# Cross scores over 64 contracted rows, two heads in each 32-row slot of the attention output, and permuting transposes

**Profile.** How to read it: one execution, slowest core, us unless ns; L and a number is a source line. 1 busy time by engine, 2 the same in 40 slices (tenths; PEclk the granted TensorE clock), 3 DMA queues, 4 the chain that set the end, 5 groups by cost and what they waited for, 6 DMA issues and landing times.

```text
span 1924.1 us, 26887 instructions
## 1 busy us (share of the span) xinstructions
PE 1552.1 (81%) x9716; PEld 658.3 (34%) x9750; DVE 1206.8 (63%) x4073; ACT 800.2 (42%) x994; POOL 302.1 (16%) x373
## 2 busy tenths in 40 slices
PE   4887989887777677667878887979889898989876
PEld 2112233334354444333333323333332333333242
DVE  5977767515168687777799667767566675643041
ACT  0064436462415143232554554535454343545512
POOL 2001110111121313112112101211112111101020
PEclk8588879998978696876887997989899798999977
DMA  6102010000000001001002010010101002000000
GB/s 208 50 2 52 17 35 1 3 1 1 10 5 24 1 2 50 1 1 52 1 1 82 1 51 2 17 36 1 52 1 52 1 1 52 1 9 6 1 6 6
DMA packets 23371, 42.99 MB, mean 22 GB/s; under 512 B 5884, under 2 KB 16188, under 8 KB 22857
## 3 DMA queue, kind: packets, MB, share of 16 engines
q1 hardware_dynamic: 22664, 36.17, 6.9%
q10 hardware_dynamic: 576, 5.11, 0.7%
HBM read 30.18 MB, written 11.08 MB: 21 GB/s over the span
## 4 chain that ended last, share of the span: by engine, by line
PE 55%; DVE 25%; ACT 9%; issue 7%; POOL 2%; DMA 1%; SPq 1%; DVEq 0%; ACTq 0%; POOLq 0%
PE ps L806 7%; DVE mx L1533 7%; PE ps L788 4%; PE ps L824 4%; PE ps L701 4%; PE ps L976 3%; PE ps L987 3%; PE ps L893 3%; ACT ptc L1118 3%; PE ps L793 3%; PE ps L906 3%; PE ps L868 2%; PE ps L638 2%; DVE ps L1530 2%; PE ps L897 2%
## 5 line engine op out<-in xcount | busy, mean ns | idle before, releaser
L1060 ACT ACTIVATE pt<-ps 128x1024 f32<-128x1024 f32 x384 | 389.0, 1023 | 465.8 <-PE ps L788 275.0
L1533 DVE TENSOR_REDUCE mx<-ps 128x1 f32<-128x512 f32 x512 | 322.5, 681 | 79.4 <-PE ps L701 78.5
L701 PE MATMUL ps<-kstack,qstack 48*128 48x512 bf16 x768 | 226.3, 443 | 46.8 <-DVE mx L1533 25.9
L806 PE MATMUL ps<-pt,vs 128*16 128x512 f32 x1536 | 217.8, 641 | 0.4 <-ACT pt L1060 0.4
L1530 DVE CUSTOM_DVE_ANT_0 ps<-ps,smask 128x512 f32<-128x512 f32 x256 | 171.4, 715 | 69.8 <-PE ps L701 69.5
L788 PE MATMUL ps<-qstack,kstack 51*128 51x512 bf16 x768 | 170.3, 418 | 32.5 <-DMA qstack<-m_parts 7.5
L701 PEld LDWEIGHTS ps<-kstack,qstack 48*128 48x128 bf16 x768 | 50.7, 95 | 263.9 <-issue 124.4
L1600 DVE RECIPROCAL mrden<-ps 128x16 f32<-128x16 f32 x64 | 16.2, 254 | 192.3 <-PE ps L824 192.1
L1555 DVE TENSOR_REDUCE cmx<-ps 128x8 f32<-128x616 f32 x96 | 76.1, 796 | 71.5 <-PE ps L868 36.1
L1118 ACT ACTIVATE ptc<-ps,kbias 77x1024 f32<-77x1024 f32 x64 | 67.8, 1106 | 83.8 <-PE ps L906 73.9
L976 PE MATMUL ps<-gact,w 128*128 128x512 f32 x160 | 94.2, 720 | 4.8 <-DVE wmx L1555 2.5
(11 more groups left out here) (225 smaller groups left out, 2511.4 us busy)
## 6 DMA issues: line engine op xcount, KB each, us to landing
qk_parts<-split SPq DMA_DIRECT2D x72, 128.0 KB, 2.4
qstack<-qk_parts SPq DMA_DIRECT2D x48, 96.0 KB
kstack<-qk_parts SPq DMA_DIRECT2D x48, 96.0 KB
qstack<-qk_parts SPq DMA_DIRECT2D x48, 64.0 KB
kstack<-qk_parts SPq DMA_DIRECT2D x48, 64.0 KB
w<-in_w ACTq DMA_DIRECT2D x1, 1856.0 KB, 10.2
w<-in_w ACTq DMA_DIRECT2D x1, 1728.0 KB, 14.1
qstack<-qk_parts SPq DMA_DIRECT2D x48, 32.0 KB
```

Source lines behind the costliest of these rows:

```text
L701: pe.matmul(take(*key)[:, :], qstack[r:r + STACK_Q, j * N + t * P:j * N + (t + 1) * P], kstack[r:r + STACK_Q, j * N:(j + 1) * N], start=Tr ...
L806: mm = pe.matmul(ob[o_r:o_r + VS, :], vs[:, (kt * H + hh) * VS:(kt * H + hh + 1) * VS], pt[:, o_p:o_p + N], start=kt == 0, stop=kt == TT - 1)
L1060: act.activation(pt[:, o_p:o_p + 2 * N], bank_of(*key)[:, :], ACT.Exp, scale=SCALE)\
L1533: dve.tensor_reduce(m1, bank[:, :], AX_X, ALU.max).then_inc(*emptied(*key))
```

**Timings so far.**

| what | value |
|---|---|
| time, median of 3 runs | 1923.68 us |
| profiled execution | 1926.19 us, span 1924.1 us |
| TensorE busy (matmul) | 1552.1 us (81%) |
| VectorE busy | 1206.8 us (63%) |
| ScalarE busy | 800.2 us (42%) |
| GpSimd busy | 302.1 us (16%) |
| mean granted TensorE clock | 0.856 of full |

**Computes.**

```python
# layers 0, 2, 3 (gates, shifts, masks and biases differ from layer to layer)
q, k, v = split(ln(x) @ W_qkv + b_qkv)
attn = softmax(einsum('bhqd,bhkd->bhqk', q, k) * scale)
x = x + gate_a * (einsum('bhqk,bhkd->bhqd', attn, v) @ W_proj + b_proj)
q_c = ln(x) @ W_qc + b_qc
k_c, v_c = split(context @ W_kvc + b_kvc)
c_attn = softmax(einsum('bhqd,bhsd->bhqs', q_c, k_c) * scale)
x = x + einsum('bhqs,bhsd->bhqd', c_attn, v_c) @ W_cproj + b_cproj
x = x + gate_m * (gelu(ln(x) @ W_mlp1 + b_mlp1) @ W_mlp2 + b_mlp2)
# layer 1: softmax inside windows; in the cross part
top_s, top_i = top_k(scores, 16); attn = softmax(top_s); vg = v gathered at top_i
```

**Patch.** In the cross-attention of layers 0, 2 and 3, queries and maxima come to lie beside each other in 64 rows (`qmax`), and keys and head masks likewise (`kmax`), so that one matmul over 64 rows replaces two over 32. For this the queries are projected a second time, 32 columns at a time, into the banks of the turned maxima; ScalarE copies two banks where it copied one; GpSimd builds two more key tiles and VectorE fills their sources. In all layers an attention output adds two heads into the same 32-row slot, with 18 columns of values each (the second head's nine behind the first one's): two banks to a pair instead of four. `out_proj` then needs 8 transposes instead of 16, against a permutation that puts all denominators at the end, and VectorE divides two token tiles at a time. The streams R and M have two steps fewer each, so the interleaving moves.

```diff
@@ out_proj, TensorE
-                for t in range(TT):
+                for k in range(TT // 2):
...
-                    for g in range(G):
...
-                        mm = pe.transpose(to, src[:, g * N + t * P:g * N + (t + 1) * P], ident[:, :])
+                    for t, i in product((2 * k, 2 * k + 1), range(2)):
+                        o = (t % 2 * 2 + i) * P
+                        mm = pe.transpose(bank[:, o:o + P], src[:, i * N + t * P:i * N + (t + 1) * P], order[:, :])
@@ cross_attention, TensorE
-                    turn_maxima(("R", l, b, "cT"), cmx)
+                    at = [take("R", l, b, "cT", i) for i in range(2)]
+                    for i, r in product(range(2), (0, HALF)):
+                        pe.matmul(at[i][r:r + VW, :], wcol(l, "qc", r + i * VW, VW), hT[:, :], start=True, stop=True)
+                    pe.wait_ge(*is_read("R", l, b, "cm", 2 * TT - 1))
+                    for i in range(2):
+                        for t, r in product(range(TT), (VW, HALF + VW)):
+                            mm = pe.matmul(at[i][r:r + VW, t * P:(t + 1) * P], cmx[:, t * VW:(t + 1) * VW], ident[:, :],
+                                           start=True, stop=True)
+                        mm.then_inc(*filled("R", l, b, "cT", i))
...
+                        if r in (2, 4):
+                            key = ("R", l, b, "co", r // 2 - 1)
+                            ob = take(*key)
...
+                            for u, g in product(range(2), range(G)):
+                                o_p = (u * HG + 2 * (g % 2) + g // 2) * N
+                                mm = pe.matmul(ob[g * VW:g * VW + VS, :], head_values(vc, g * HG + r - 2 + u),
+                                               ptc[0:LC, o_p:o_p + N], start=u == 0, stop=u == 1)
...
                                 for u in range(2):
-                                    g = 2 * p + u
-                                    pe.matmul(pair[0:LC, u * N:(u + 1) * N], kblk[group(g), r * LC:(r + 1) * LC],
-                                              qT[group(g), :], start=True, stop=False)
-                                for u in range(2):
-                                    g = 2 * p + u
-                                    mm = pe.matmul(pair[0:LC, u * N:(u + 1) * N], neghot[group(g), r * P:r * P + LC],
-                                                   mT4[group(g), :], start=False, stop=True)
+                                    half = slice(u * HALF, (u + 1) * HALF)
+                                    mm = pe.matmul(pair[0:LC, u * N:(u + 1) * N], kmax[p][half, r * LC:(r + 1) * LC],
+                                                   qmax[p][half, :], start=True, stop=True)
@@ head_values, new
+            def head_values(v, slot, t=0):
+                o = t * VROW + slot // 2 * 3 * VU + slot % 2 * VU
+                return v[:, o:o + VS]
@@ rest, ScalarE
-                    copy(mT4[:, :], ("R", l, b, "cT"))
+                    for i in range(2):
+                        key = ("R", l, b, "cT", i)
...
+                            act.activation(qmax[i], bank_of(*key)[:, :], ACT.Identity,
+                                           bias=halfbias[:, l + i:l + i + 1]).then_inc(*emptied(*key))
...
-                        if r > 0:
-                            copy(oec[:, (r - 1) * N:r * N], ("R", l, b, "co", r - 1))
+                        if r in (2, 4):
+                            k = r // 2 - 1
+                            copy(oec[:, k * N:(k + 1) * N], ("R", l, b, "co", k))
@@ ahead of the cross scores, GpSimd
+                    keys(kblk, kcT, headmask4, HG)
+                    for i in range(2):
+                        last = keys(kmax[i], kcs[i], halfmask[:, i * HG:(i + 1) * HG], HG)
@@ out_proj, VectorE
-                    step(dve.reciprocal(rd, o4[:, :, HD]))
-                    dve.tensor_tensor(tokens[:, t * P:(t + 1) * P].rearrange("p (h n) -> p h n", n=HD),
-                                      o4[:, :, 0:HD], rd.unsqueeze(2).broadcast_to([P, H, HD]), ALU.mult)\
-                       .then_inc(*emptied(*key))
+                    step(dve.reciprocal(rd.rearrange("p (k n) -> p k n", k=4), o3[:, :, at:at + H // 2]))
+                    for j in range(2):
...
+                        ins = dve.tensor_tensor(to, o_j, by, ALU.mult)
+                    ins.then_inc(*emptied(*key))
```

More of the change, by code:

```diff
@@ L23 @@
 VW = 32
-VS = 16
+VU = HD + 1
+VS = 2 * VU
+VROW = G * HG // 2 * 3 * VU
 SCALE = float(HD) ** -0.5
@@ L112, in a_uses @@
         for r in range(HG + 1):
-            yield ([("P", ("ws", r, p)) for p in range(2)] if r < HG else []) + ([("O", ("o", r - 1))] if r else [])
+            yield ([("P", ("ws", r, p)) for p in range(2)] if r < HG else []) + ([("O", ("o", r // 2))] if r % 2 else [])
         return
@@ L132, in out_proj_uses @@
 def out_proj_uses():
-    yield from ([("S", ("ot", t))] for t in range(TT))
+    yield from ([("S", ("ot", k))] for k in range(TT // 2))
     yield [("S", ("onT",))]
@@ L154, in r_uses @@
         yield from ([("P", ("cm", i))] for i in range(2 * TT))
-        yield [("S", ("cT",))]
+        yield [("S", ("cT", i)) for i in range(2)]
         for r in range(HG + 1):
-            yield ([("P", ("cs", r, p)) for p in range(2)] if r < HG else []) + ([("S", ("co", r - 1))] if r else [])
+            yield (([("S", ("co", r // 2 - 1))] if r in (2, 4) else []) +
+                   ([("P", ("cs", r, p)) for p in range(2)] if r < HG else []))
 def m_uses(l, b):
@@ L325, in build @@
         split = sb("split", [P, 2 * 3 * N], BF16)
-        vs_of = [sb(f"vs{i}", [P, TT * H * VS]) for i in range(2)]
+        vs_of = [sb(f"vs{i}", [P, TT * VROW]) for i in range(2)]
         qstacks = [sb(f"qstack{i}", [P, PAIRS * N], BF16) for i in range(2)]
@@ L345, in build @@
         mon, moT = gact[:, 0:N], gact[:, 3 * N:4 * N]
-        kblk, mT4 = kwide[:, 0:HG * LC], kwide[:, HG * LC:HG * LC + N]
+        kblk = kwide[:, 0:HG * LC]
+        kcs = [kwide[:, 3 * HG * LC + i * LC:3 * HG * LC + (i + 1) * LC] for i in range(2)]
+        kmax = [kwide[:, (1 + i) * HG * LC:(2 + i) * HG * LC] for i in range(2)]
+        qmax = [e[:, i * N:(i + 1) * N] for i in range(2)]
         msplit = split[0:H, 0:3 * N]
@@ L753, in window_attention @@
                     if r > 0:
-                        key = ("A", l, b, "o", r - 1)
-                        ob = take(*key)
+                        key = ("A", l, b, "o", (r - 1) // 2)
+                        ob = take(*key) if r % 2 else bank_of(*key)
                         for p in range(2):
@@ L784, in attention @@
                         pair = take(*key)
-                        col_ = (2 * g + half) * N
+                        col_ = (half * G + g) * N
                         for u in range(2):
@@ L798, in attention @@
                         g, kt = divmod(j, TT)
-                        key = ("A", l, b, "o", g)
-                        ob = take(*key) if kt == 0 else bank_of(*key)
+                        key = ("A", l, b, "o", g // 2)
+                        ob = take(*key) if j % (2 * TT) == 0 else bank_of(*key)
                         for half in range(2):
@@ L803, in attention, with out_proj @@
                         for u, half in product(range(2), range(2)):
-                            hh = u * PAIRS + 2 * g + half
                             o_r, o_p = (u * 2 + half) * VW, (j % 2) * HG * N + (half * 2 + u) * N
-                            mm = pe.matmul(ob[o_r:o_r + VS, :], vs[:, (kt * H + hh) * VS:(kt * H + hh + 1) * VS],
-                                           pt[:, o_p:o_p + N], start=kt == 0, stop=kt == TT - 1)
+                            mm = pe.matmul(ob[o_r:o_r + VS, :], head_values(vs, (u * 2 + half) * HG + g, kt),
+                                           pt[:, o_p:o_p + N], start=j % (2 * TT) == 0,
+                                           stop=j % (2 * TT) == 2 * TT - 1)
                         mm.then_inc(att_done.sem, 1)
                     yield
-            def out_proj(which, l, b, i, src, last, weight, order, tokens, channels):
+            def out_proj(which, l, b, j, src, last, weight, order, tokens, channels):
                 pe.wait_ge(*is_read(*last))
-                for t in range(TT):
-                    key = (which, l, b, "ot", t)
+                for k in range(TT // 2):
+                    key = (which, l, b, "ot", k)
                     bank = take(*key)
-                    for g in range(G):
[L818 to L823, removed]
-                        mm = pe.transpose(to, src[:, g * N + t * P:g * N + (t + 1) * P], ident[:, :])
+                    for t, i in product((2 * k, 2 * k + 1), range(2)):
+                        o = (t % 2 * 2 + i) * P
+                        mm = pe.transpose(bank[:, o:o + P], src[:, i * N + t * P:i * N + (t + 1) * P], order[:, :])
                     mm.then_inc(*filled(*key))
                     yield
-                for t in range(TT):
```

(88 more changed lines are left out.)

150 lines of the change are left out of this document (92 added, 58 removed).

**Effect.** Run time went down by 1.6%.

The changed kernel takes 1895.47 us (median of 4 runs, 1892.29 to 1899.75) against 1924.06 us of the kernel before: ratio 0.9843, 95% interval 0.9827 to 0.9859. The forecast was 1883 us, 1850 to 1915. The profiled execution has a span of 1897.7 us, before 1924.1.

What follows compares the result with a forecast made beforehand. The prediction took TensorE to bound the kernel where the change acts (busy 81% of the span, 55% of the chain of waits). Its terms, -35 - 10 - 10 + 15 = -40 us, gave 1883 us, range 1850 to 1915.

Steps and rivals of the forecast that it cites:

- the packing: Two heads per slot in all layers: 35 us on the path from halved transposes, 10 us from fewer reciprocals and output copies.
- The transposes: Attention outputs: half of 512 transposes go, 55 us of TensorE's busy time, about 35 us of it on the path.
- The scores: Cross scores: a round still takes about 1.8 us; 0.4 us saved in each of 48 rounds, 10 us on the path.
- The added work: Second projection, turned maxima and one more ScalarE copy: about 3 us a pair, 36 us in all, perhaps 15 on the path.
- strongest rival: Second projection, copies and key tiles exposed before cross scores, saved transposes hidden under exponentials: about 1940 us; slower by over 0.5%: 0.07.
- The other engines: Half as many reciprocals on VectorE (16 us) and half the output copies on ScalarE: 10 us counted for both.

**Why the prediction was right in its direction and wrong in its parts.**

**Main cause.** The kernel got faster, by 28.6 us where 40 were forecast, because two heads in one slot halve the transposes and let TensorE and ScalarE make and copy the outputs of two rounds at once. This packing is worth 25 us by itself, but only with the steps of the interleaved streams kept where they were: with packing alone (two heads in a slot, the scores still over 32 rows) and the steps as before, the kernel took 1900.45 us (ratio 0.9866); with packing alone as the change has it, which has two steps fewer in two of the interleaved streams, it took 1931.8 us (1.0024). The 64-row scores bring little alone (0.9985), but with the steps moved they take the kernel from 1.0024 to 0.9843. So the measured gain is packing's, and the scores make up for the moved steps.

Which part of packing carries the 25 us is not shown, as no run has the halved transposes without the outputs of two rounds. By TensorE's work the transposes would be nearly all of it: packing with the old steps takes 39 us of work away (table below), and 256 transposes more in the changed kernel add 36. By place they would not: in the profiled executions, which differ by 28.2 us, the stretches from the first cross score to the last cross output of all pairs but the last shorten from 251.3 to 230.6 us, and no transpose of an attention output runs there. TensorE's idle time in them falls from 46.1 to 32.3 us. Before, ScalarE's exponentials of a round waited for the outputs of the round before, as the pages before and after show:

```profile
L1118 ACT ACTIVATE ptc<-ps,kbias 77x1024 f32<-77x1024 f32 x64 | 67.8, 1106 | 83.8 <-PE ps L906 73.9
...
L1141 ACT ACTIVATE ptc<-ps,kbias 77x1024 f32<-77x1024 f32 x64 | 67.5, 1104 | 50.4 <-PE ps L916 50.4
```

That the time lies inside the stated range is in part luck. The forecast gave the packing 45 us and took the scores with their added work for a loss of 5, so by its sum packing alone would have taken some 1880 us; that kernel took 1931.8. The moved steps, which it left out, cost 30 us there, and the scores, whose worth it did not see, bring 35 back.

**The transposes: the mechanism held, the size didn't.** The prediction took 55 us off TensorE and counted 35 us of it on the path, from the transposes' share in the chain of waits. The busy time did fall, from 110 to 59.8 us. But making all transposes of the changed kernel twice cost only 15 us, so the 35 us are not borne out (a price of adding them, taken here for the price of the half that went). A share in the chain says what was waited for, not what remains when it goes: other waits and the clock move in. Worked out from the trace (TensorE's busy time in the intervals of each granted clock; a busy us at the lower clock counts as half a us of work and half a us of loss; the first 25 to 28 us, which have no clock record, and what follows the last addition to x are left out; us). "Scores alone" is the kernel before with the 64-row scores, "transposes twice" the changed kernel with each of these transposes made twice:

```
                                  work   loss at the lower clock   idle
before                            1321            223               351
after                             1285            218               367
packing alone                     1274            240               387
packing alone, steps as before    1282            226               357
scores alone                      1323            217               355
transposes twice                  1321            191               366
```

Packing alone takes 47 us of work away and gets 36 us of idle time and 17 us of lower clock back. The whole change takes 36 away and gets 16 us of idle time back.

**The scores: a saving that was sized too small.** The prediction said that a round of scores takes about 1.8 us before and after, since four matmuls over 32 rows run side by side and two over 64. It counted 0.4 us saved in each of 48 rounds, 10 us of it on the path. It read the 1.8 us from one round of 1.9 us. Over all rounds the score matmuls cover 127.0 us before and 93.4 after, 0.7 us less for each. At nearly the full clock, in layer 2 and the first two pairs of layer 3, a round cost about 2.4 us before (9.5 to 9.9 us for four) and 1.93 after. In the last pair, where nothing else runs, it cost 3.5 us before (14.1 us for four), at a granted clock of 0.5 to 0.56. That TensorE runs two tiles of 64 rows side by side is in the Trainium skill, TensorEngine Tiling (Array Packing), Theoretical Speedup, which gives up to 2 times where a small dimension, here the contraction, is at most 64; the trace agrees, with four matmuls of 512 float32 columns in 1.95 us where one alone takes 1.13.

In the ten pairs of layers 0 and 2 and the first two of layer 3 the shorter scores alone brought no time (1252.8 us, before 1244.1). With the 64-row scores put into the kernel before, they cover 32 us less (127.0 to 95.1), but the second projection and the turned maxima cover 19 us more (33.3 for 14.3), and by the table TensorE's work stays as it was (1323 us for 1321). In the last pair the new scores shorten the stretch to the last output from 28.2 to 16.3 us, and with the scores alone to 18.0 us: that is where their own gain lies.

**The lower clock in the last pair.** The records of the granted clock know two levels, half and full (1.2 and 2.4 GHz). Its mean over that stretch is 0.68 of full before, 0.56 with packing alone, 1.00 with the scores alone and 0.98 after; TensorE is idle there for 9.3, 9.2, 5.8 and 4.2 us. After, the clock rises at 1851.0 us, while the second projection and the turned maxima run (1848.6 to 1852.2); before, it is at half from 1859.5 to 1876.6 us, over the turned maxima alone and into the second round of scores. So most of what a round gains there, 3.5 us to 2.0, is the clock: an estimate from the 2.4 us that it cost before at nearly the full clock. The Trainium skill, TensorE: Matmul & The Clock Gate, What's actually happening, says that the default state is throttled and activity releases the throttle; the trace agrees, and it agrees where the transposes made twice raise the mean clock from 0.854 to 0.878.

**The added work: too dear.** The prediction charged about 3 us a pair, 36 us in all and 15 of them on the path, to the second projection, the turned maxima and one more copy. The first two run side by side and cost 30.3 - 14.3 = 16 us of TensorE in all, where the charge for them was about 33. Its strongest rival, 1940 us because the second projection lies open ahead of the scores, didn't come: in the last pair, where it does lie open, the time fell from 65.3 to 52.6 us. Not priced were the four small copies of keys on VectorE at the start of each pair, 0.95 us, which hold a bank 1.2 us longer; making them twice cost 8 us by the ratios, which the spread of its runs (1898.20 to 1909.03 us) leaves uncertain.

**The other engines: not shown on the path.** The prediction counted 10 us for fewer reciprocals on VectorE and fewer copies on ScalarE, and no run has these apart. Reciprocals and divisions fall by 16 us, but with the key copies VectorE is busier than before (1206.8 to 1211.1 us). ScalarE's copies of attention outputs fall from 76.9 to 38.5 us.

**The moved steps: a term that was missing.** That two streams have two steps fewer was known and got no price. With the 32-row scores it costs 30 us (ratios 1.0024 and 0.9866), with the 64-row scores 4 us (0.9843 and 0.9824), since there the 22 us lost in these ten pairs come back as 17 us in layer 1. It isn't the order of outputs and scores: with the next scores issued ahead of the outputs, packing alone took 1932.86 us. With the steps moved, one step more of self-attention scores (two in place of one) lies within the cross scores, and one more of row maxima, and TensorE waits there for 6.7 to 6.9 us in place of 2.6 to 3.2; which of these waits carries the 30 us is not shown.

**What stays open.** Besides the last pair's 10.3 us, the 64-row scores alone lost more than that in two others: the second pair of layer 0 took 101.2 us at a granted clock of 0.865 (before 91.9 at 0.963), the last of layer 1 139.2 at 0.816 (before 131.5 at 0.857). No run shows why the clock fell there.

**What to carry to other kernels.**

Where several streams are interleaved by evenly spaced steps, a change in the number of steps is a change of its own: put idle steps back and time it apart, since with the old scores it was worth more here (30 us) than the whole gain of the change, and with the new ones only 4. Read the cost of a group from all its rounds and stages, not from one good round. Don't take a share of the chain of waits for what its removal brings: the transposes held 4% of it, some 77 us, and adding back the half that went cost 15.

**What the runs showed of the hardware.**

Less work on TensorE can go with more time at the lower clock: with packing alone, 47 us of work less, it lost 240 us to the lower clock where it had lost 223. The work by itself doesn't decide it, as the same packing with the steps as before, 39 us of work less, lost 226. With 256 transposes more than the changed kernel TensorE lost 191 us where that one lost 218, so added work of 36 us at full clock cost 15 us of time.

Small copies on VectorE cost by the piece: of 77 elements, plain copies of 32 rows took 0.22 to 0.24 us each and those of 128 rows 0.24; with a bias added, 32 rows took 0.28 to 0.30 us and 128 rows 0.29 to 0.30.
